# Moving the high/low splits of five tables in the first two tiles of an embedding-and-MLP kernel

**Trace summary.** How to read it: one execution, slowest core, us unless ns; L and a number is a source line. 1 busy time by engine, 2 the same in 40 slices (tenths; PEclk the granted TensorE clock), 3 DMA queues, 4 the chain that set the end, 5 groups by cost and what they waited for, 6 DMA issues and landing times.

```text
span 364.4 us, 13658 instructions
## 1 busy us (share of the span) xinstructions
PE 341.0 (94%) x6141; PEld 307.9 (84%) x6141; DVE 230.6 (63%) x219; ACT 181.2 (50%) x315; POOL 260.2 (71%) x278
## 2 busy tenths in 40 slices
PE   0987998899999999999999999999999999999977
PEld 0867897799998899989899899989899899967766
DVE  3899798989295665949395665939385665511003
ACT  2565556545443545445543545445444545464622
POOL 5777777777777777777777777777777777777700
PEclk9998999999999999999999999999999999999999
DMA  5999543344333333423333433323332332122100
GB/s 180 281 306 335 131 112 83 80 102 101 80 81 88 91 89 85 92 76 98 89 82 83 91 98 81 89 79 93 89 87 84 85 96 61 52 54 59 54 11 3
DMA packets 25694, 36.54 MB, mean 100 GB/s; under 512 B 8682, under 2 KB 19571, under 8 KB 25636
## 3 DMA queue, kind: packets, MB, share of 16 engines
q0 software_dynamic: 8768, 17.97, 19.1%
q1 hardware_dynamic: 16292, 16.53, 16.9%
q10 hardware_dynamic: 576, 1.16, 1.0%
HBM read 35.63 MB, written 0.01 MB: 98 GB/s over the span
## 4 chain that ended last, share of the span: by engine, by line
PE 85%; DVE 6%; DMA 3%; ACT 2%; issue 2%; SPq 1%; DVEq 0%; ACTq 0%
PE pick L704 19%; PE pick L705 19%; PE layer L784 18%; PE dots L721 12%; PE turned L674 9%; DMA raw<-in_picked 3%; DVE onehot L589 3%; PE pick L701 2%; DVE lo L607 2%; PE pick L784 1%; PE layer L746 1%; SPq L309 1%; ACT eT L393 1%; ACT layer L386 1%; ACT hi L377 1%
## 5 line engine op out<-in xcount | busy, mean ns | idle before, releaser
L296 POOL DMA_INDIRECT rows<-in_tbl,index x272 | 258.2, 949 | 85.1 <-issue 80.2
L589 DVE TENSOR_TENSOR onehot<-ids_of,numbers 128x1024 fp32r<-128x1024 int32 (+1 forms) x158 | 192.2, 1262 | 87.2 <-PE pick L705 81.2
L704 PE MATMUL pick<-onehot,hi 128*128 128x256 f32 x638 | 166.2, 298 | 15.7 <-DVE lo L599 9.2
L705 PE MATMUL pick<-onehot,lo 128*128 128x256 f32 x638 | 158.5, 285 | 0.0
L704 PEld LDWEIGHTS pick<-onehot,hi 128*128 128x128 f32 x638 | 123.5, 194 | 19.9 <-DVE lo L599 9.2
L705 PEld LDWEIGHTS pick<-onehot,lo 128*128 128x128 f32 x638 | 124.0, 194 | 0.2
L393 ACT COPY eT<-turned 128x512 f32<-128x512 f32 (+2 forms) x75 | 46.6, 622 | 50.1 <-PE turned L674 48.3
L721 PEld LDWEIGHTS dots<-eT 128*27 128x27 f32 x4096 | 43.4, 104 | 16.6 <-issue 7.1
L721 PE MATMUL dots<-eT 128*27 128x27 f32 x4096 | 51.8, 192 | 3.4 <-issue 1.7
L406 ACT COPY pickedT<-pick 128x256 f32<-128x256 f32 x79 | 29.5, 373 | 46.9 <-PE pick L705 43.1
L674 PE MATMUL turned<-ident,rows 128*128 128x128 f32 x257 | 43.4, 284 | 0.9 <-ACT eT L393 0.5
(11 more groups left out here) (67 smaller groups left out, 131.6 us busy)
## 6 DMA issues: line engine op xcount, KB each, us to landing
ids_of<-in_picked_ids SPq DMA_DIRECT2D x79, 128.0 KB
rows<-in_tbl,index POOLq DMA_INDIRECT x272
raw<-in_picked SPq DMA_DIRECT2D x6, 512.0 KB, 8.3
raw<-in_picked SPq DMA_DIRECT2D x2, 640.0 KB, 8.0
raw<-in_picked ACTq DMA_DIRECT2D x2, 512.0 KB, 6.6
w1s<-in_w SPq DMA_DIRECT2D x1, 768.0 KB
w2s<-in_w SPq DMA_DIRECT2D x1, 512.0 KB
index<-in_ids SPq DMA_DIRECT2D x1, 189.0 KB, 11.4
```

Source lines behind the costliest of these rows:

```text
L296: pool.indirect_dma_start(rows[:, n % 2, a, :], None, all_tables[f], bass.IndirectOffsetOnAxis(ap=index[:, n, f:f + 1].bitcast(U32), axis= ...
L589: nc.vector.tensor_tensor(onehot[:, i % RING, 0:n, :], ids_of[:, at % ID_SLOTS, :].unsqueeze(1).to_broadcast([128, n, UNIT]), numbers[:, c ...
L704: nc.tensor.matmul(bank[:, 0:UNIT], hi[:, part], onehot[:, i % RING, c, :], start=first, stop=False)
L705: op = nc.tensor.matmul(bank[:, 0:UNIT], lo[:, part], onehot[:, i % RING, c, :], start=False, stop=last)
```

**Starting point.**

| what | value |
|---|---|
| median of 3 runs | 365.87 us (365.52 to 366.99) |
| the profiled execution's own time | 366.35 us |
| its span in the profile | 364.4 us |
| PE (TensorE) busy | 341.0 us, 94% |
| POOL (GpSimd) busy | 260.2 us, 71% |
| DVE (VectorE) busy | 230.6 us, 63% |
| ACT (ScalarE) busy | 181.2 us, 50% |
| mean granted TensorE clock | 0.995 |

**Computes.**

```python
e = jnp.stack([tbl_0[ids[:, 0]], ..., tbl_26[ids[:, 26]]], axis=1)     # (2048, 27, 128)
dot = jnp.einsum('bnd,bmd->bnm', e, e)
z = dot.reshape(2048, 27 * 27)[:, tri_indices]                         # the 351 pairs
h = jnp.concatenate([z, dense_ctx], axis=1)                            # (2048, 367)
h = jnp.maximum(h @ W_top1 + b_top1, 0.0)                              # 512
h = jnp.maximum(h @ W_top2 + b_top2, 0.0)                              # 256
y = h @ W_top3
```

**Modification.** The splits of tables 5, 6, 7 and 9 come at fixed bunches of unit 1 (3, 6, 9 and 14) instead of just ahead of their own picks (bunches 10, 12, 14 and 18); ScalarE stages them correspondingly earlier. Table 0 is staged in PSUM like the others, and its subtraction reads the high part from there. Table 8's parts are staged ahead of the pick's copy that used to stand before them.

```diff
+SPLIT_AT = {5: 3, 6: 6, 7: 9, NP - 1: 14}
...
 def pieces():
-    for k in HIGH_ORDER[1:]:
+    for k in HIGH_ORDER:
...
 # ScalarE
             split_high(0)
+            stage_high(0, 0, 1)
             split_high(1)
...
             split_high(8)
-            copy_picks(BUNCHES)
             stage_high(8, 0, 1, 2)
             copy_picks(BUNCHES)
+            copy_picks(BUNCHES)
             split_high(5)
-            stage_high(5, 0)
+            stage_high(5, 0, 1)
...
-            stage_high(5, 1)
             split_high(NP - 1)
             for j in range(NB):
                 copy_turned(0, j)
...
-                if j == 2:
+                if j == 0:
+                    stage_high(6, 0, 1)
+                elif j == 2:
+                    stage_high(7, 0, 1)
                     place_picked(0, 0)
                 elif j == 3:
                     place_picked(0, 1)
+            stage_high(NP - 1, 0, 1)
             for n in range(1, TILES - 2):
                 copy_turned(n, 0)
                 if n == 1:
-                    stage_high(6, 0, 1)
+                    stage_high(NP - 1, 2)
...
-                if n == 1:
-                    stage_high(7, 0, 1)
...
-                if n == 1:
-                    stage_high(NP - 1, 0, 1)
...
-                if n == 1:
-                    stage_high(NP - 1, 2)
...
 # VectorE
             def split_low(k):
-                if k == 0:
-                    dve.wait_ge(hi_split, 1)
-                    columns = chunks_of(k)
-                    nc.vector.tensor_tensor(lo[:, columns], raw[:, columns], hi[:, columns].bitcast(F32),
-                                            ALU.subtract).then_inc(first_split, 1)
-                    return
...
-                    (u, k), part = PICKS[at // BUNCHES], at % BUNCHES
-                    if u == 1 and part == 0 and (k in UNSPLIT or k == NP - 1):
-                        split_low(k)
+                    for k in SPLIT_AT:
+                        if at == BUNCHES * FIRST_PICK[1] + SPLIT_AT[k]:
+                            split_low(k)
                     one_hots(at)
...
 # TensorE
                     elif u <= 1 and i % BUNCHES == 0:
-                        if k == 0:
-                            pe.wait_ge(first_split, 1)
-                        else:
-                            pe.wait_ge(lo_piece, pieces_until(k))
+                        pe.wait_ge(lo_piece, pieces_until(k))
```

More of the change, by code:

```diff
@@ L209, in build @@
         hi_split, hi_staged = sem("hi_split"), sem("hi_staged")
-        first_split, lo_piece = sem("first_split"), sem("lo_piece")
+        lo_piece = sem("lo_piece")
         dots_cleared = sem("dots_cleared")
```

**After the run.** The kernel needs nearly the same time, 0.41% less.

The changed kernel took 364.42 us, median of 6 runs (364.14 to 364.64), against 365.78 us (365.33 to 367.02): 1.36 us less, at a ratio of 0.9959 with a 95% interval of 0.9943 to 0.9975. Repeated later, on the chip of the last experiments, it took 364.20 against 365.45 us (0.9957, 0.9935 to 0.9979), 1.25 us less. The forecast was 364.9 us, a gain of 0.9 us. The profiled execution took 364.64 us, its span is 362.7 us, 1.7 us less than before.

What follows compares the result with a forecast made beforehand. The prediction took TensorE, busy from 76 us on, and GpSimd's back-to-back gathers as nearly coinciding bounds. With the front gain absorbed, 365.87 - 0.93 = 364.94 us; it forecast 364.9 us, range 364.2 to 366.2.

Steps and rivals of the forecast that it cites:

- Two limits that nearly coincide: Whole run: TensorE, busy without a break from 76 us, and GpSimd's 272 back-to-back gathers both bound the kernel, nearly coinciding at the end.
- The gather beside table 0's subtraction costs 0.93 us, and all later gathers inherit it: Near 7.95 to 9.17 us: one gather takes 1.87 instead of 0.94 us; without the stretch the whole train comes 0.93 us earlier.
- The splits moved into tile 0 give TensorE some 2 us, and tile 1's waits go: Front, 40 to 76 us: earlier one-hots of tile 1 save at most 3.3 us of TensorE's waits, an estimated 2 us net.
- The new waits in tile 0: Tile 0: three added splits of 1.28 us each give some of TensorE's front gain back as new waits there.
- the earlier staging of the longest table: Front: staging the longest table earlier was claimed to be worth 0.2 us at most.
- A TensorE that comes 2 us earlier waits that much longer for rows: End, around tile 14: TensorE arriving 2 us earlier waits 2 us longer there for gathered rows.
- The front gain is absorbed at the end, so that only the 0.93 us of the gathers count: End: TensorE's 2 us front gain doesn't reach the end by itself; only the gather train's 0.93 us shortens the run.
- The sum: Whole run: 365.87 - 0.93 = 364.94 us, with the front gain absorbed.
- The strongest way to slower, a fall of the clock after the new wait at 326 us: End: a wait of some 1.5 us lowers TensorE's clock, losing 1.5 to 1.7 us, ending near 366.6 us; slower by over 0.5%: 0.05.

**Why the prediction was right, and which of its terms was not.**

The main cause: an unbroken train of 274 gathers on GpSimd ends the changed kernel's run, and the change lets the long part of that train start earlier, by 0.93 us in the profiled executions, because table 0's subtraction on VectorE now reads one operand from PSUM and no longer stretches the gather beside it. Holding back nothing but the gathers, by 0.70 and 1.41 us in the changed kernel, cost 0.75 and 1.19 us: it took 364.95 and 365.39 instead of 364.20 us, and the kernel before 365.45 us. Table 0's high part read from PSUM, put alone into the kernel before, took that from 365.74 to 364.68 us.

*Two limits that nearly coincide: right.* With four early gathers left out the kernel before went from 365.74 to 364.62 us and the changed one to 362.67 us, so in both the gathers cost time, and without them TensorE's path is not far behind. (The prediction had TensorE busy without a break from 76 us on; in the kernel before that holds up to 324 us, and from there on it stood idle for 4.0 us.)

*The gather beside table 0's subtraction costs 0.93 us, and all later gathers inherit it: right.* In the trace before, that gather took 1.87 us, after the change 0.94; no other gather was stretched in either. The stretch isn't fixed: 0.93, 0.79, 0.43 and 0.32 us in four executions with the subtraction's operands in SBUF, as the gather began earlier or later under it. In the Trainium skill, SBUF — State Buffer, section "Who interferes with whom", a VectorE instruction with two SBUF inputs contends with a GpSimd instruction that reads SBUF (the gather reads its row numbers there), and the second one waits for the first. The traces agree: the gather that began 1.06 us before the subtraction's end and the one that began 0.44 us before it ended 0.81 and 0.82 us after that end, and beside subtractions that read PSUM gathers took 0.94 us.

*The splits moved into tile 0 give TensorE some 2 us, and tile 1's waits go: right, and a little small.* TensorE left tile 1 2.54 us earlier, 1.78 us of it won in tiles 0 and 1. The new waits in tile 0 came as said, 0.67 and 1.03 us. By the pick that follows the long wait near 33 us 0.76 us had been won, where 0.2 was allowed for the earlier staging of the longest table; the wait itself went from 2.07 to 1.79 us.

*A TensorE that comes 2 us earlier waits that much longer for rows: right in kind.* It waited 1.15 and 0.39 us at the last two tiles, where it had waited 0.34: 1.2 us more, as the gathers came 1.1 us earlier too.

*The front gain is absorbed at the end, so that only the 0.93 us of the gathers count: the step that missed.* The gain was 1.36 us, and 1.25 us when repeated. The sum read the kernel before from one profiled execution, in which TensorE waited 0.34 us for rows, so that an earlier TensorE seemed worth nothing. Over many runs TensorE comes now before and now after the rows, because its granted clock falls to half for three to four microseconds in most runs of the kernel before: 19 of 29 on the last chip show a mean granted clock under 1.00, and in the profiled executions 0.995 went with one such fall and 0.991 with two. Where it didn't fall the step held: the kernel before took 364.83 us, the changed one 364.13 us, and the changed one with its gathers held back by 0.70 us 364.72 us, which leaves the front 0.1 us (10, 9 and 7 runs). With one fall the kernel before took 365.83 us and with two 367.08 us (14 and 5 runs). In the changed kernel, with 2.5 us in hand, one fall showed as 0.3 us (364.55 against 364.23 us, three and two runs; a sixth run, with two falls, took 364.14 us). So the front wasn't wasted: over all runs, with the gathers held back by 0.70 us, the change still gave 0.5 us (0.9982, 0.9960 to 1.0004, which just includes nothing), against 0 in the sum; up to 0.2 us of that is still the gathers', held back by less than the 0.93 us of the stretch. And table 0 from PSUM alone, with the splits where they had been, gave 1.06 us (0.9957, 0.9934 to 0.9981), where the wait in the trace leaves 0.34; part of it may be TensorE's, whose picks near 59 us came 0.66 us earlier with it. The two parts don't add; how much is each one's isn't settled closer than that.

*The strongest way to slower, a fall of the clock after the new wait at 326 us: it happens, in few runs.* In the repeated execution of the changed kernel that was profiled, TensorE waited 1.01 us for rows at 325.52 us, and the clock was granted as follows (the stretch and its length, busy time of PE, PEld, DVE, ACT and POOL, then clock, DMA share, GB/s):

```profile
318.00:326.00 8.00, 5.77 (x235) 4.18 (x229) 1.58 (x2) 4.67 (x7) 6.17 (x7) 1.00 0.24 61
326.00:331.00 5.00, 4.08 (x137) 3.37 (x136) 0.00 (x0) 2.02 (x4) 3.78 (x5) 0.66 0.21 57
331.00:336.00 5.00, 5.00 (x146) 3.96 (x145) 1.01 (x2) 2.53 (x4) 3.77 (x5) 1.00 0.22 56
```

That run took 365.6 us, 1.4 us more than the median. Of that kernel's twelve runs two had two falls and one had one, by their mean granted clock, so the median doesn't show it. (Five of the six profiled executions that had a wait of 0.97 to 1.18 us there show the fall, but profiled runs were mostly among the slowest of their kernels.) In the first profiled execution of the changed kernel a wait of 1.15 us in the same place brought no fall. Nor does the fall always cost time: with table 0's subtraction put back whole into SBUF a run with it took 364.58 us, 0.2 us under that kernel's median, and TensorE still waited 0.25 us for the last rows.

**What to carry to other kernels.**

An engine that issues without a break from start to end can set the floor of the run even when it is only 71% busy, as GpSimd is here, and hardly anybody seems to wait for it: compare when its last item lands with when it is needed. A stall of that engine in the first microseconds was paid at the end nearly in full here (1.41 us put in cost 1.19 us), so look there for what stretches its instructions. And where two limits lie within a microsecond, one trace shows which of them won that time, not what each costs; a known delay put into one of them does.

**What the runs showed of the hardware.**

One gather of 128 rows took 0.94 us on GpSimd and the next followed after 1.25 us, for 341 us on end in the changed kernel. The last one's rows were used 2.7 us after its start (344.16 to 346.82 us).

TensorE's clock fell to 1.2 GHz not only after the wait of about 2 us near 33 us, but in some executions after shorter ones. In the kernel before with table 0 from PSUM it fell at 71 us, after waits of 0.65 and 0.72 us for one-hots at 58.66 and 68.97 us and one of 0.8 us for the packed pairs (windows, columns as in the windows above):

```profile
64.00:71.00 7.00, 5.64 (x102) 4.99 (x100) 7.00 (x9) 3.23 (x5) 5.17 (x7) 1.00 0.32 84
71.00:75.00 4.00, 3.80 (x56) 3.58 (x57) 3.19 (x4) 1.65 (x5) 3.08 (x4) 0.57 0.40 98
75.00:80.00 5.00, 5.00 (x136) 4.79 (x127) 3.33 (x3) 1.80 (x5) 3.78 (x5) 1.00 0.40 86
```

In the profiled execution of the kernel before, with waits at least as long in the same place (1.11, 0.85 and 0.82 us), it didn't fall there:

```profile
71.00:75.00 4.00, 3.18 (x85) 2.97 (x85) 4.00 (x4) 2.31 (x5) 3.07 (x4) 1.00 0.36 76
```

These falls are part of why the times of the kernel before spread over 4 us (363.95 to 367.91 us) on one chip: the medians of its runs with none, one and two falls, told by the mean granted clock, are 364.83, 365.83 and 367.08 us, and within each group the runs still differ by 1.4 to 2.5 us.
